# Two layers that alternate by unit on TensorE, and a weight matrix fetched from HBM instead of copied on chip

## The chip, the cores and the metric

One Trainium2 chip; the kernel runs on one of its cores. The metric is the device time of one execution in microseconds, lower is better. A core has five engines with queues of their own, TensorE (PE), VectorE (DVE), ScalarE (ACT), GpSimd (POOL) and SyncE (SP), which meet only at semaphores, and 16 DMA engines that move data for all of them.

## What is computed

A decoder layer over 64 sequences of 64 tokens of width 128: banded attention, cross attention in which each query keeps its 6 best keys per head, and a feed-forward part with 8 experts, each part followed by a layer norm. The change is in the feed-forward part alone:

```python
eid = jnp.argmax(x @ centroids.T, axis=-1)
alpha = jax.nn.sigmoid(jnp.sum(x * centroids[eid], axis=-1, keepdims=True))
xn = (x - mu) * jax.lax.rsqrt(var + EPS)
xln = xn * ln_g[eid] + ln_b[eid]
for e in range(E):                                   # E = 8, D = 128, F = 512
    h = jax.nn.relu(xln @ w1[e] + b1[e])
    ffn = ffn + onehot[:, e:e + 1] * (h @ w2[e] + b2[e])
out = x + alpha * ffn                                # then a last layer norm
```

All of it is float32.

## The kernel before

The first stage takes the 4096 tokens in 16 pairs of 128 through both attentions, finds each token's expert, and scatters the token's row by an indirect DMA into `slots`, a buffer in HBM in which each expert has a region of its own. VectorE then works out a table: which tile of 128 rows belongs to which expert and where it begins. The expert stage reads that table. It has 40 tiles, taken as 20 pairs of two units (u = 0, 1), each unit with one expert.

A pair passes through four steps in four turns of a pipeline written out by hand; turn i works on pair a = i (scale), b = i - 1 (hidden), c = i - 2 (result) and d = i - 3 (store). `pipeline` writes six turns out, puts the rest into a hardware loop of two turns a round, and drains in three. The order of each engine's queue is the order of the code:

- SyncE (`load_rows`, L375 to L388): reads the pair's two row numbers from `row_code`, and for each unit waits until the rows of the pair before last are used (`norm_done`, `res_done`), then fetches 128 rows into `g_in`. `g_in` has two buffers, by odd and even pair.
- VectorE (L935 to L986): g_norm(a), y_sb(c) for both units, g_out(d) for both, zz(c) for both, the statistics g_stats and g_mv (c), and g_ln_t(a). At the top of each round it reads the round's experts from `round_code`.
- TensorE (L1220 to L1250): second layer (c) of both units into `bank_v` and `bank_c`, first layer (b) of both units into `bank_s`, then the transposes of g_norm(a). The second layer waits for `ht_done`, the first for `gt_done` (g_ln_t) and `w1_done`.
- ScalarE (L667 to L690): the two small steps of the last norm (d), the eight Relu pieces h_t (b), and the copy of the two units' first-layer matrices out of `w1_sb`, which holds all 8 experts, into `w1_own` (`own_weights`, L661).
- GpSimd (L499 to L524): g_tok(c), the row numbers of the output, which has two buffers and waits until the stores that read the same buffer two pairs ago have landed (`stored`); the two indirect stores of g_out(d), here store 0 and store 1; then g_two and g_cols (a), whose `res_done` frees `g_in`.

The wait of g_tok and the two stores read so:

```python
after_alone(pool, (stored[odd][0], 16 * (c >> 1)), (stored[odd][1], 16 * (c >> 1)),
                  (res_done[0], c + 1), (res_done[1], c + 1))
pool.tensor_copy(g_tok[:, odd, :], g_cols[:, odd, :, TOK - D]).then_inc(tok_done, 1)
```

The experts' matrices w1, w2 and the bias b2 are loaded to the chip during the first stage, one expert with each of its last eight pairs (`load_expert`, L322).

Of the kernel before, what the change touches and what calls it, by code (L numbers as in the profile page):

```python
# [26 lines left out]
F32, I32, U32, BF16 = mybir.dt.float32, mybir.dt.int32, mybir.dt.uint32, mybir.dt.bfloat16  # L27
# [3 lines left out]
P = 128  # L31
# [9 lines left out]
EXPERTS, F = 8, 512  # L41
# [21 lines left out]
def build(nc, x, ctx, w_qkv, b_qkv, ln_w, ln_b, wq, bq, wk, bk, wv, bv, wo, bo,  # L63
          centroids, ffn_g, ffn_b, w1, b1, w2, b2, out, slots):
    es = ExitStack()
    with es:
        def sb(name, shape, dt=F32):
            return es.enter_context(nc.sbuf_tensor(name, shape, dt))
# [4 lines left out]
        def sem(name):  # L73
            return es.enter_context(nc.semaphore(name))
# [29 lines left out]
        b1_t = par_t[:, B1_AT:B1_AT + EXPERTS * FC]  # L104
        x_bias = par_t[:, X_BIAS_AT:X_BIAS_AT + 3]
        qk_bias = par_t[:, QK_BIAS_AT:QK_BIAS_AT + 2]
        w1_sb = sb("w1_sb", [P, EXPERTS, F])
        w2_sb = sb("w2_sb", [P, EXPERTS, FC * D])
        b2_sb = sb("b2_sb", [P, EXPERTS, D])

# [70 lines left out]
        two_codes = sb("two_codes", [1, ROUNDS + 1])  # L181
        round_code = sb("round_code", [1, ROUNDS], I32)
        row_code = sb("row_code", [1, EPAIRS], I32)

        g_in = sb("g_in", [P, 2, 2, ROW])
        g_norm = sb("g_norm", [P, 2, D])
        g_ln_t = sb("g_ln_t", [P, 2, P])
        w1_own = sb("w1_own", [P, 2, F])
        h_t = sb("h_t", [P, 2, F])
        g_two = sb("g_two", [P, 2, 2, D])  # L190
        g_cols = sb("g_cols", [P, 2, 2, ROW - D])
# [53 lines left out]
        pad_done, padded, list_step, tab_ps, table_done = (  # L245
            sem(n) for n in ("pad_done", "padded", "list_step", "tab_ps", "table_done"))

        norm_done, gt_ps, gt_done, w1_done, h_ps, ht_done, res_done, y_ps, y_done, zz_done = (
            [sem(f"{n}{u}") for u in range(2)]
            for n in ("norm_done", "gt_ps", "gt_done", "w1_done", "h_ps", "ht_done", "res_done", "y_ps", "y_done", "zz_done"))  # L250
        gbn_done, gmv_done, glnv_done, grstd_done, gout_done = (
            [sem(f"{n}{u}") for u in range(2)]
            for n in ("gbn_done", "gmv_done", "glnv_done", "grstd_done", "gout_done"))
        tok_done = sem("tok_done")

        g_arrived = [[sem(f"g_arrived{q}{u}") for u in range(2)] for q in range(2)]
        stored = [[sem(f"stored{q}{u}") for u in range(2)] for q in range(2)]

        def after(eng, what, n):

            if not (isinstance(n, int) and n <= 0):
                eng.wait_ge(what, n)  # L262
# [40 lines left out]
        KDIAG = 16 * (HEADS // 2)  # L303
        PAR_IN = 16 * 8
        LN_IN = 16 * 3
        EXPERT_IN = 16 * 3 * EXPERTS

        block = es.enter_context(nc.Block())

# [2 lines left out]
        def _(sp):  # L312
# [7 lines left out]
                sp.dma_start(c_in[:, odd], ctx[bass.ds(n * PAIR, PAIR), :].rearrange("(u p) d -> p u d", p=P)).then_inc(c_arrived[odd], 16)  # L320

            def load_expert(e):  # L322
                sp.dma_start(w1_sb[:, bass.ds(e, 1), :], w1[bass.ds(e, 1)].rearrange("e d f -> d e f")).then_inc(expert_in, 16)
                sp.dma_start(w2_sb[:, bass.ds(e, 1), :].rearrange("p e (c d) -> p (e c) d", c=FC),
                             w2[bass.ds(e, 1)].rearrange("e (c p) d -> p (e c) d", p=P)).then_inc(expert_in, 16)
                sp.dma_start(b2_sb[:, bass.ds(e, 1), :].rearrange("p e d -> p (e d)"),
                             b2[bass.ds(e, 1)].to_broadcast([P, D])).then_inc(expert_in, 16)
# [47 lines left out]
            def load_rows(n, odd, first=False):  # L375
                code = sp.value_load(row_code[0:1, bass.ds(n, 1)], min_val=0, max_val=2 ** (2 * R_BITS) - 1)
                rows_at = [(((code >> (R_BITS * u)) & (2 ** R_BITS - 1)) * P).with_bounds(max_val=EXPERTS * REGION)
                           for u in range(2)]
                if first:
                    for at in rows_at:  # L380
                        sp.compute_val(at)
                    sp.wait_ge(padded, 16 * (EXPERTS + 1))
                    sp.wait_ge(scattered, 16 * 2 * PAIRS)
                for u in range(2):

                    after_alone(sp, (norm_done[u], n - 1),
                                    (res_done[u], n - 1), also=[rows_at[u]])
                    sp.dma_start(g_in[:, odd, u, :], slots[bass.ds(rows_at[u], P), :]).then_inc(g_arrived[odd][u], 16)  # L388

            for n in range(4):  # L390
                load_rows(n, n % 2, n == 0)
            with sp.Fori(2, EPAIRS // 2) as r:
                for odd in range(2):
                    load_rows(2 * r + odd, odd)


        @block.gpsimd
# [135 lines left out]
        def _(act):  # L533
# [122 lines left out]

            pad_regions(act, range(EXPERTS // 2, EXPERTS))
            act.wait_ge(table_done, 2)
            act.wait_ge(expert_in, EXPERT_IN)

            def own_weights(n, u, expert):  # L661

                after_alone(act, (h_ps[u], n))
                act.activation(w1_own[:, u, :], w1_sb[:, bass.ds(expert, 1), :].rearrange("p e f -> p (e f)"),  # L664
                               ACT.Copy).then_inc(w1_done[u], 1)

            def expert_turn(i, on, odd, expert):  # L667
                scale, hidden, result, store = on
                a, b, d = i, i - 1, i - 3
                if store:  # L670
                    for u in range(2):
                        act.wait_ge(gmv_done[u], d + 1)
                        act.activation(g_lnv[:, u:u + 1], g_mv[:, u, 1:2], ACT.Ln, bias=EPS).then_inc(glnv_done[u], 1)
                        act.wait_ge(glnv_done[u], d + 1)
                        act.activation(g_rstd[:, u:u + 1], g_lnv[:, u:u + 1], ACT.Exp, scale=-0.5).then_inc(grstd_done[u], 1)
                if hidden:

                    own = [expert(odd, 1, u) for u in range(2)]
                    for e in own:
                        act.compute_val(e)  # L680
                for u in range(2):
                    if hidden:
                        after_alone(act, (y_ps[u], b),
                                         (h_ps[u], b + 1))
                        for k in range(FC):
                            act.activation(h_t[:, u, P * k:P * k + P], bank_s[:, u, P * k:P * k + P], ACT.Relu,  # L686
                                           bias=b1_t[:, bass.ds(own[u] * FC + k, 1)]).then_inc(ht_done[u], 1)
                if scale:
                    for u in range(2):
                        own_weights(a, u, expert(odd, 0, u))  # L690

            pipeline(act, expert_turn, EXPERT_STAGES, EPAIRS, EXPERT_STAGES + 2, lambda r: round_experts(act, r))

# [2 lines left out]
        def _(dve):  # L696
# [193 lines left out]
            def listed(instruction):  # L890
# [30 lines left out]
            by_pair = tab_row[:].rearrange("p c (n u) -> p c n u", u=2)  # L921
            listed(dve.scalar_tensor_tensor(out=pair_code[:, 2:2 + EPAIRS], in0=by_pair[:, 0, :, 1],
                                            scalar=float(2 ** E_BITS), in1=by_pair[:, 0, :, 0], op0=ALU.mult, op1=ALU.add))
            dve.scalar_tensor_tensor(out=row_code[:], in0=by_pair[:, 1, :, 1], scalar=float(2 ** R_BITS),
                                     in1=by_pair[:, 1, :, 0], op0=ALU.mult, op1=ALU.add).then_inc(table_done, 1)

# [8 lines left out]
            def expert_turn(i, on, odd, expert):  # L935
# [8 lines left out]
                if result:  # L944

                    own = [expert(odd, 2, u) for u in range(2)]
                    for e in own:
                        dve.compute_val(e)  # L948
                    for u in range(2):
                        after(dve, zz_done[u], c)  # L950
                        dve.wait_ge(y_ps[u], c + 1)
                        dve.tensor_tensor(y_sb[:, u, :], (bank_v, bank_c)[u][:, 0:D],  # L952
                                          b2_sb[:, bass.ds(own[u], 1), :].rearrange("p e f -> p (e f)"),
                                          ALU.add).then_inc(y_done[u], 1)
                if store:
                    for u in range(2):
                        after(dve, stored[1 - odd][u], 16 * (d >> 1))
# [2 lines left out]
                                          ALU.subtract, ALU.mult).then_inc(gout_done[u], 1)  # L960
                if result:
                    for u in range(2):

                        after(dve, gout_done[u], c)
                        dve.wait_ge(res_done[u], c + 1)
                        dve.wait_ge(y_done[u], c + 1)
                        dve.scalar_tensor_tensor(out=zz[:, u, :], in0=y_sb[:, u, :], scalar=g_cols[:, odd, u, GATE - D:GATE - D + 1],  # L967
                                                 in1=g_two[:, odd, u, :], op0=ALU.mult, op1=ALU.add).then_inc(zz_done[u], 1)
                    for u in range(2):
                        after_alone(dve, (zz_done[u], c + 1))  # L970
                        dve.bn_stats(g_stats[:, u, :], zz[:, u, :]).then_inc(gbn_done[u], 1)  # L971
# [20 lines left out]
        def _(pe):  # L992
# [227 lines left out]
            def expert_turn(i, on, odd, expert):  # L1220
# [7 lines left out]
                for u in range(2):  # L1228
                    if result:
# [4 lines left out]
                                                    w2_sb[:, bass.ds(own[u], 1), D * k:D * k + D].rearrange("p e d -> p (e d)"),  # L1234
                                                    start=(k == 0), stop=(k == FC - 1))
                        last.then_inc(y_ps[u], 1)
                for u in range(2):
                    if hidden:
                        after(pe, ht_done[u], FC * b)
                        pe.wait_ge(gt_done[u], b + 1)  # L1240
                        pe.wait_ge(w1_done[u], b + 1)
                        for k in range(FC):
                            last = nc.tensor.matmul(bank_s[:, u, P * k:P * k + P], w1_own[:, u, P * k:P * k + P],  # L1243
                                                    g_ln_t[:, u, :], start=True, stop=True)
                        last.then_inc(h_ps[u], 1)
                if scale:
# [33 lines left out]
```

## Time and profile before

| what | value |
|---|---|
| time, median of 3 runs | 399.86 us (399.15 to 400.43) |
| the profiled execution's own time | 400.47 us |
| its span, first to last instruction | 398.7 us |
| busy share PE, PEld, DVE, ACT, POOL | 82%, 61%, 79%, 64%, 39% |
| expert stage, first g_in issued to last store | 286.9 to 391.1 us |

A busy share is a mean over stages with different limits; a row of a stage says more. PE is a TensorE matmul, PEld its weight load. Each float32 matmul of the kernel shows as two in the rows. An engine's queue (SPq, POOLq) holds its waits, its register work and the issue of its DMAs, none of which counts as busy.

### The profile page before, as it was taken

How to read it: one execution, taken by the hardware profiler on the slowest of the kernel's cores; microseconds unless marked ns; L12 is line 12 of the kernel's file. 1: busy time of each engine (PE TensorE's matmuls, PEld its weight loads, DVE VectorE, ACT ScalarE, POOL GpSimd, SP SyncE). 2: the span in 40 equal slices, each digit the busy share in tenths (PEclk: the TensorE clock that was granted, in tenths of full speed). 3: DMA queues.
4: the chain of work that ended last, by engine and by line, in shares of the span. 5: the costliest groups of instructions: out<-in, count | busy, mean ns of one | idle time of the engine just before them, and what ended most of it. 6: DMA issues, size and time to landing. Idle time of an engine off the chain costs nothing. (4 is left out here: it accounts for less than half of the span.)

```text
span 398.7 us, 13210 instructions
## 1 busy us (share of the span) xinstructions
PE 326.8 (82%) x3364; PEld 243.3 (61%) x3396; DVE 314.7 (79%) x1550; ACT 256.3 (64%) x747; POOL 155.8 (39%) x364
## 2 busy tenths in 40 slices
PE   4568999999999999999999987774099999899930
PEld 3435576676675665665675654452089888888820
DVE  0458799999999999999999988634558888888850
ACT  1435777677687677678678766431139888888830
POOL 5611221441441441451351342121234777667661
PEclk9988999999999999999999999865569999999985
DMA  3121111111233233133133101000211212121100
GB/s 102 52 55 40 29 47 43 46 52 40 53 105 94 57 102 99 50 102 104 47 102 82 42 23 28 8 15 14 81 44 44 60 53 59 48 58 55 40 20 0
DMA packets 36272, 21.90 MB, mean 55 GB/s; under 512 B 5177, under 2 KB 34169, under 8 KB 36234
## 3 DMA queue, kind: packets, MB, share of 16 engines
q1 hardware_dynamic: 33316, 16.91, 16.4%
q0 software_dynamic: 2304, 4.27, 3.2%
q8 instruction: 16, 0.26, 0.3%
q10 hardware_dynamic: 614, 0.28, 0.2%
q14 instruction: 22, 0.18, 0.2%
HBM read 12.37 MB, written 5.39 MB: 45 GB/s over the span
## 5 line engine op out<-in xcount | busy, mean ns | idle before, releaser
L728 DVE MAX8 top<-bank_s 128x8 f32<-128x64 f32 x512 | 69.8, 211 | 7.9 <-PE bank_s L1010 7.9
L553 ACT ACTIVATE p_t<-bank_s 128x1024 f32<-128x1024 f32 x32 | 32.8, 1024 | 37.7 <-PE bank_s L1046 37.7
L686 ACT ACTIVATE h_t<-bank_s,par_t 128x128 f32<-128x128 f32 x160 | 43.6, 381 | 18.6 <-PE bank_s L1243 18.6
L481 POOL DMA_INDIRECT slots<-rows,slot x32 | 31.7, 990 | 56.2 <-DVE slot L870 51.3
L514 POOL DMA_INDIRECT out<-g_out,g_tok x40 | 39.9, 998 | 21.3 <-POOL g_tok L508 10.3
L459 POOL CAST parts<-top 128x16 bf16<-128x16 f32 x32 | 6.5, 202 | 105.3 <-DVE top L728 105.3
L1243 PE MATMUL bank_s<-g_ln_t,w_own 128*128 128x128 f32 x320 | 41.5, 285 | 0.6 <-DVE g_ln_t L985 0.5
L1243 PEld LDWEIGHTS bank_s<-g_ln_t,w_own 128*128 128x128 f32 x320 | 38.9, 199 | 2.5 <-issue 1.6
L734 DVE TENSOR_TENSOR out_of<-bank_s,top 128x1024 bf16<-128x1024 f32 x32 | 39.0, 1217 | 0.4
L1010 PE MATMUL bank_s<-k_diag,qx_t 64*64 64x512 f32 x256 | 36.4, 640 | 3.1 <-DMA k_diag<-kx_t 3.1
L1046 PEld LDWEIGHTS bank_s<-ident,prob 128*128 128x128 f32 x256 | 28.3, 144 | 16.0 <-ACT prob L559 15.6
L559 ACT ACTIVATE prob<-bank_s 128x1024 f32<-128x1024 f32 x32 | 32.6, 1019 | 5.9 <-PE bank_s L1037 5.5
L1046 PE MATMUL bank_s<-ident,prob 128*128 128x128 f32 x256 | 35.5, 283 | 0.3
L1233 PE MATMUL bank_v<-w_sb,h_t 128*128 x160 | 23.7, 293 | 5.4 <-ACT h_t L686 5.4
L664 ACT ACTIVATE w_own<-w_sb 128x512 f32 x40 | 23.8, 673 | 6.4 <-DVE round_code L930 6.4
L942 DVE TENSOR_SCALAR g_norm<-g_in 128x128 f32<-128x128 f32 x40 | 17.4, 511 | 11.2 <-issue 6.8
L1233 PEld LDWEIGHTS bank_v<-w_sb,h_t 128*128 128x128 f32 x160 | 20.5, 197 | 8.6 <-issue 8.5
L1175 PE MATMUL bank_s<-x_t,wqkv_sb 128*128 128x256 f32 x64 | 19.0, 421 | 5.2 <-ACT x_t L624 2.7
L1095 PE MATMUL bank_s<-p_t,v_diag 128*32 128x64 f32 x1024 | 18.4, 226 | 5.3 <-ACT p_t L553 5.2
L1095 PEld LDWEIGHTS bank_s<-p_t,v_diag 128*32 128x32 f32 x1024 | 16.2, 114 | 8.8 <-issue 8.8
L1233 PE MATMUL bank_c<-w_sb,h_t 128*128 x160 | 21.6, 278 | 0.0
L523 POOL TENSOR_TENSOR g_two<-g_in 128x128 f32<-128x128 f32 x40 | 16.3, 407 | 12.6 <-DMA g_in<-slots 6.8
(189 smaller groups left out, 789.4 us busy)
## 6 DMA issues: line engine op xcount, KB each, us to landing
k_diag<-kx_t SPq DMA_DIRECT2D x128, 32.0 KB, 2.0
w_sb<-in_L_ffn_w SPq DMA_DIRECT2D x16, 256.0 KB, 2.7
g_in<-slots SPq DMA_DIRECT2D x40, 66.0 KB, 1.8
x_in<-in_x SPq DMA_DIRECT2D x16, 128.0 KB, 2.8
c_in<-in_ctx SPq DMA_DIRECT2D x16, 128.0 KB, 2.1
out<-g_out,g_tok POOLq DMA_INDIRECT x40, 2.2
slots<-rows,slot POOLq DMA_INDIRECT x32, 2.3
b_sb<-in_L_ffn_b SPq DMA_DIRECT2D x8, 64.0 KB, 3.5
```

What stands on the lines that cost most here:

```text
L481: pool.indirect_dma_start(out=slots[:], out_offset=bass.IndirectOffsetOnAxis(ap=slot[:, u:u + 1], axis=0), in_=rows[:, u, :], in_offset=No ...
L514: pool.indirect_dma_start(out=out, out_offset=bass.IndirectOffsetOnAxis(ap=g_tok[:, 1 - odd, u:u + 1], axis=0), in_=g_out[:, 1 - odd, u, : ...
L553: act.activation(p_t[:, u].rearrange("p j q -> p (j q)"), bank_s[:, 2 * u:2 * u + 2, :].rearrange("p b n -> p (b n)"), ACT.Copy).then_inc( ...
L559: act.activation(prob[:, u].rearrange("p h k -> p (h k)"), bank_s[:, 2 * u:2 * u + 2, :].rearrange("p b n -> p (b n)"), ACT.Exp, scale=flo ...
L686: act.activation(h_t[:, u, P * k:P * k + P], bank_s[:, u, P * k:P * k + P], ACT.Relu, bias=b1_t[:, bass.ds(own[u] * FC + k, 1)]).then_inc( ...
L728: last = dve.max(top8[:, u, h, :], bank_s[:, 2 * u + h // (HEADS // 2), SEQ * (h % (HEADS // 2)):SEQ * (h % (HEADS // 2)) + SEQ])
L734: dve.tensor_tensor(out_of[:, u], of_unit(u), top8[:, u, :, TOP - 1:TOP].to_broadcast([P, HEADS, SEQ]), ALU.is_lt).then_inc(out_done[u], 1)
L1010: last = nc.tensor.matmul(bank_s[SEQ * q:SEQ * q + SEQ, 2 * u + c, :], qx_t[half, 1 - odd, P * u + SEQ * q:P * u + SEQ * q + SEQ], k_diag[ ...
L1046: last = nc.tensor.transpose(bank_s[:, 2 * u + j // 4, P * (j % 4):P * (j % 4) + P], flat[:, P * j:P * j + P], ident[:])
L1095: last = nc.tensor.matmul(bank_s[32 * t:32 * t + 32, 2, at:at + SEQ], v_diag[:, odd, 2 * u + q, 4 * b + t, :], p_t[:, u, 4 * b + t, SEQ * ...
L1233: last = nc.tensor.matmul((bank_v, bank_c)[u][:, 0:D], h_t[:, u, P * k:P * k + P], w2_sb[:, bass.ds(own[u], 1), D * k:D * k + D].rearrange ...
L1243: last = nc.tensor.matmul(bank_s[:, u, P * k:P * k + P], w1_own[:, u, P * k:P * k + P], g_ln_t[:, u, :], start=True, stop=True)
```

## The change

TensorE takes the second layer of unit 0, the first layer of unit 0, then the second and the first of unit 1. The copy of all eight w1 in `w1_sb` is gone, and with it ScalarE's copies: SyncE fetches each unit's matrix (256 KB) from HBM into `w1_own`, which gets two buffers, right behind the rows of the same pair (`load_weights`), when the first layer two pairs before has been computed. The matrices of pairs 0 and 1 are fetched ahead of the first rows. VectorE writes one more small table (`load_code`) and takes g_out ahead of y_sb, and y_sb and zz by unit.

```diff
-        w1_sb = sb("w1_sb", [P, EXPERTS, F])
+        load_code = sb("load_code", [1, EPAIRS], I32)
-        w1_own = sb("w1_own", [P, 2, F])
+        w1_own = sb("w1_own", [P, 2, 2, F])
+        w1_arrived = [sem(f"w1_arrived{q}") for q in range(2)]
-        EXPERT_IN = 16 * 3 * EXPERTS
+        EXPERT_IN = 16 * 2 * EXPERTS
...
             def load_expert(e):
-                sp.dma_start(w1_sb[:, bass.ds(e, 1), :], w1[bass.ds(e, 1)].rearrange("e d f -> d e f")).then_inc(expert_in, 16)
...
+            def load_weights(n, odd):
+                code = sp.value_load(load_code[0:1, bass.ds(n, 1)], min_val=0, max_val=2 ** (2 * E_BITS) - 1)
+                own = [(code >> (E_BITS * u)) & (EXPERTS - 1) for u in range(2)]
+                for u in range(2):
+                    after_alone(sp, (h_ps[u], n - 1), also=[own[u]])
+                    sp.dma_start(w1_own[:, odd, u, :], w1[bass.ds(own[u], 1)].rearrange("e d f -> d (e f)"))\
+                        .then_inc(w1_arrived[odd], 16)
+
+            for n in range(2):
+                load_weights(n, n % 2)
             for n in range(4):
                 load_rows(n, n % 2, n == 0)
+                if n > 1:
+                    load_weights(n, n % 2)
             with sp.Fori(2, EPAIRS // 2) as r:
                 for odd in range(2):
                     load_rows(2 * r + odd, odd)
+                    load_weights(2 * r + odd, odd)
...
-            act.wait_ge(expert_in, EXPERT_IN)
-            def own_weights(n, u, expert):
-                after_alone(act, (h_ps[u], n))
-                act.activation(w1_own[:, u, :], w1_sb[:, bass.ds(expert, 1), :].rearrange("p e f -> p (e f)"),
-                               ACT.Copy).then_inc(w1_done[u], 1)
...
-                if scale:
-                    for u in range(2):
-                        own_weights(a, u, expert(odd, 0, u))
...
+            dve.tensor_copy(load_code[:], pair_code[:, 2:2 + EPAIRS])
...
+                if store:
+                    (g_out of both units: moved here, ahead of y_sb)
+                if result:
                     for u in range(2):
                         after(dve, zz_done[u], c)
                         dve.wait_ge(y_ps[u], c + 1)
                         dve.tensor_tensor(y_sb[:, u, :], ...).then_inc(y_done[u], 1)
-                if store:
-                    (g_out of both units)
-                if result:
-                    for u in range(2):
                         after(dve, gout_done[u], c)
                         dve.wait_ge(res_done[u], c + 1)
                         dve.wait_ge(y_done[u], c + 1)
...
                         last.then_inc(y_ps[u], 1)
-                for u in range(2):
                     if hidden:
                         after(pe, ht_done[u], FC * b)
                         pe.wait_ge(gt_done[u], b + 1)
-                        pe.wait_ge(w1_done[u], b + 1)
+                        pe.wait_ge(w1_arrived[1 - odd], 32 * ((b >> 1) + 1))
                         for k in range(FC):
-                            last = nc.tensor.matmul(bank_s[:, u, P * k:P * k + P], w1_own[:, u, P * k:P * k + P],
+                            last = nc.tensor.matmul(bank_s[:, u, P * k:P * k + P], w1_own[:, 1 - odd, u, P * k:P * k + P],
                                                     g_ln_t[:, u, :], start=True, stop=True)
```

## Rows read from the trace of the kernel before

**Rows 1.** Steady stretch: us, busy us (count) by engine, clock, DMA share, GB/s.
```profile
300.00:375.00 75.00, 69.61 (x566) 64.75 (x565) 64.69 (x230) 63.05 (x234) 51.67 (x108) 1.00 0.19 54
```

**Rows 2.** Waits of 300 to 375: us in total, times, longest us.
```profile
POOL out L514 <- POOL g_tok L508: 8.9, 15, 0.7
POOL g_tok L508 <- POOL g_cols L524: 6.1, 15, 0.4
PE bank_v L1233 <- ACT h_t L686: 5.2, 12, 0.8
```

**Rows 3.** GpSimd in order of time: start, us, engine, line [idle before, releaser].
```profile
303.21 1.01 POOL L514 DMA_INDIRECT out<-g_out,g_tok  x1 [3.97 <-DVE g_out L959]
...
332.32 0.98 POOL L514 DMA_INDIRECT out<-g_out,g_tok  x1 [0.30 <-issue]
...
333.64 0.22 POOL L524 COPY g_cols<-g_in 128x4 f32<-128x4 f32 x1
...
334.77 0.28 POOL L508 CAST g_tok<-g_cols 128x2 uint32<-128x2 f32 x1 [0.41 <-POOL g_cols L524]
335.63 1.02 POOL L514 DMA_INDIRECT out<-g_out,g_tok  x1 [0.59 <-POOL g_tok L508]
336.95 1.02 POOL L514 DMA_INDIRECT out<-g_out,g_tok  x1 [0.30 <-issue]
337.99 0.41 POOL L523 TENSOR_TENSOR g_two<-g_in 128x128 f32<-128x128 f32 x1
...
381.86 1.01 POOL L514 DMA_INDIRECT out<-g_out,g_tok  x1 [0.67 <-POOL g_tok L508]
383.17 0.98 POOL L514 DMA_INDIRECT out<-g_out,g_tok  x1 [0.30 <-issue]
385.47 0.18 POOL L508 CAST g_tok<-g_cols 128x2 uint32<-128x2 f32 x1 [1.32 <-issue]
```

**Rows 4.** A wait in GpSimd's queue (ns, start); landing of 305 to 383's 34 stores.
```profile
L262 POOLq EVENT_SEMAPHORE  x1: 2238/2238/2238, 332.4 to 332.4; - x1
...
DMA to landing us min/median/max: 2.1/2.3/2.3
```

**Rows 5.** VectorE and TensorE in order of time, one turn and the next.
```profile
333.75 0.28 DVE L952 TENSOR_TENSOR y_sb<-bank_v,b_sb 128x128 f32<-128x128 f32 x1
...
334.15 0.59 DVE L959 TENSOR_SCALAR g_out<-zz,g_mv,g_rstd 128x128 f32<-128x128 f32 x2
...
335.18 0.47 DVE L971 BATCH_NORM_STATS2 g_stats<-zz 128x6 f32<-128x128 f32 x2
...
336.15 0.73 DVE L985 TENSOR_SCALAR g_ln_t<-bank_s,par_t 128x128 f32<-128x128 f32 x2
...
336.67 2.02 PE L1243 MATMUL bank_s<-g_ln_t,w_own 128*128 128x128 f32 x16
...
337.71 1.28 DVE L959 TENSOR_SCALAR g_out<-zz,g_mv,g_rstd 128x128 f32<-128x128 f32 x2
```

**Rows 6.** ScalarE's copies: busy us, mean ns, then idle before them.
```profile
L664 ACT ACTIVATE w_own<-w_sb 128x512 f32 x40 | 23.8, 673 | 6.4 <-DVE round_code L930 6.4
```

**Rows 7.** SyncE's queue: list reads (ns min/median/max, first and last), row loads, a wait.
```profile
L376 SPq TENSOR_LOAD <-row_code x5: 268/273/289, 285.7 to 294.8; - x5
...
286.87 3.29 SPq L388 DMA_DIRECT2D g_in<-slots  x4
...
L388 SPq DMA_DIRECT2D g_in<-slots x2: 338/340/342, 289.1 to 289.8; - x2
...
SPq L262 <- POOL g_cols L524: 6.9, 3, 2.4
```

**Rows 8.** VectorE's first instruction of the stage, in order of time.
```profile
288.73 0.34 DVE L942 TENSOR_SCALAR g_norm<-g_in 128x128 f32<-128x128 f32 x1 [3.02 <-DMA g_in<-slots]
```

**Rows 9.** Windows with expert loads, then other loads; landing of that store, issued 100.2.
```profile
141.00:141.50 0.50, 0.47 (x4) 0.34 (x3) 0.50 (x1) 0.49 (x3) 0.27 (x2) 1.00 0.94 354
...
100.50:101.00 0.50, 0.50 (x5) 0.45 (x6) 0.50 (x3) 0.12 (x1) 0.50 (x1) 1.00 0.69 202
...
DMA to landing us min/median/max: 3.1/3.1/3.1
```

More of the change, by code:

```diff
@@ L246, in build @@
             sem(n) for n in ("pad_done", "padded", "list_step", "tab_ps", "table_done"))
-        norm_done, gt_ps, gt_done, w1_done, h_ps, ht_done, res_done, y_ps, y_done, zz_done = (
+        norm_done, gt_ps, gt_done, h_ps, ht_done, res_done, y_ps, y_done, zz_done = (
             [sem(f"{n}{u}") for u in range(2)]
-            for n in ("norm_done", "gt_ps", "gt_done", "w1_done", "h_ps", "ht_done", "res_done", "y_ps", "y_done", "zz_done"))
+            for n in ("norm_done", "gt_ps", "gt_done", "h_ps", "ht_done", "res_done", "y_ps", "y_done", "zz_done"))
         gbn_done, gmv_done, glnv_done, grstd_done, gout_done = (
@@ L948, in expert_turn @@
                         dve.compute_val(e)
-                    for u in range(2):
[L950 to L954, printed above, removed]
                 if store:
@@ L962, in expert_turn @@
                     for u in range(2):
+                        after(dve, zz_done[u], c)
+                        dve.wait_ge(y_ps[u], c + 1)
+                        dve.tensor_tensor(y_sb[:, u, :], (bank_v, bank_c)[u][:, 0:D],
+                                          b2_sb[:, bass.ds(own[u], 1), :].rearrange("p e f -> p (e f)"),
+                                          ALU.add).then_inc(y_done[u], 1)
                         after(dve, gout_done[u], c)
```

## The prediction

> **What bounds the kernel now.** The change touches only the last stage, in which 20 pairs of token tiles go through their experts (about 286 to 391 us of the span), so I read that stage alone. First the busy times of its steady part [rows 1]: PE 69.6 of 75 us, DVE 64.7, ACT 63.1, POOL 51.7. By these TensorE is the fullest engine and GpSimd the emptiest. The waits say otherwise [rows 2]. The gap that the change is aimed at is there: TensorE waits 5.2 us for ScalarE's h_t. But GpSimd's waits name only GpSimd itself: its stores wait for g_tok and g_tok waits for g_cols, 15 times each at 0.6 and 0.4 us.
>
> Next GpSimd's instructions in order of time [rows 3]. One pair is g_tok, store 0, store 1, then g_two and g_cols for both units, then g_tok again. The first store of pair 0 (303.21) waits for VectorE's g_out; from it to that of pair 17 (381.86) there are 17 steps of 4.63 us. What is the 0.41 us before g_tok? By the code g_tok overwrites the row numbers that the stores of the turn before read, so it waits for `stored`, that is until store 1 has landed. The semaphore row agrees [rows 4]: GpSimd's queue sits 2.24 us in one wait that begins at 332.4 and so ends at 334.64, just ahead of g_tok at 334.77; store 1 went out at 332.32, and stores land 2.1 to 2.3 us after their start. In the drain nothing else is left to wait for, and g_tok still starts only 2.30 us after store 1 (383.17 to 385.47). So the stage runs at the pace of a loop on GpSimd's own queue: from store 1 by its landing to g_tok 2.45, to store 0 0.86, to store 1 1.32, 4.63 together. No TensorE and no ScalarE instruction is in it. VectorE goes at the same pace because GpSimd holds it up: its two g_out take 0.59 us in one turn and 1.28 in the next, in which they meet POOL's store 1 and g_two (336.95 to 338.40) [rows 3, 5].
>
> **Change by part.** *ScalarE's copies go.* 40 of 0.67 us, 23.8 us [rows 6]. ScalarE has 12 of 75 us idle [rows 1] and is not in the loop: 0 us. If it were, 23.8 us over 20 pairs, 1.2 us per pair, would be the most.
>
> *TensorE's order.* The same matmuls; the first layer of unit 0 moves ahead of the second layer of unit 1. It starts some 1.0 us earlier (half of the 2.02 us that two units take [rows 5]) and with it h_t, so the 5.2 us of waits [rows 2] can go: 16 pairs, 0.33 each. In exchange it asks for g_ln_t of unit 0 1.0 us earlier. In the shown turn g_ln_t starts at 336.15 and the first layer at 336.67, right behind it; so TensorE will wait there for up to 1 us, and behind that wait stands the second layer of unit 1, for which VectorE's y_sb then waits. That circle is: g_ln_t 0.4, one first-layer unit 1.0, one second-layer unit 1.0, some 0.2 of handing over, y_sb 0.3, zz 0.3, from the statistics to the next g_ln_t 0.97 (335.18 to 336.15 [rows 5]), about 4.2 us. It is under 4.63: 0 us, with little to spare.
>
> *VectorE's order.* Now g_out, then y_sb and zz of one unit, then of the other. Today the six steps from the first y_sb to the statistics take 1.43 us, 0.24 each, because none needs the one before [rows 5]. Then each zz waits for its y_sb to end, 0.28 and the handing on, so some 0.1 us twice per pair. VectorE has 0.7 us (1.28 less 0.59) of stalls per two pairs in which to hide it, so I take 0; bounds 0 and 17 x 0.2 = 3.4 us.
>
> *SyncE's queue at the start.* This is the piece I am surest of. SyncE now fetches four matrices (pairs 0 and 1) before the first rows are asked for. Today the list of rows is read at 285.7 and the first g_in goes out at 286.87; the next pair's goes out at 289.1, 2.2 us later, which is one step: the list read and decoded, two issues some 0.7 apart [rows 7]. VectorE has been idle for 3.02 us when the first g_in lands (288.73 [rows 8]), and the other engines wait for it in turn. A matrix step has the same list read and two issues, with a shorter address: 2.0 to 2.2 us. Two of them come first: 4.0 to 4.4. The data need no more: a matrix of 256 KB keeps the 16 DMA engines busy some 0.75 us (354 GB/s at 0.94 share [rows 9]), four take 3 us and run beside the issues. I take 4.1, bounds 3 and 5. Nothing covers it, as nothing else is ready. The new cast to load_code adds one small operation ahead of it, 0.2 us, as long as the small copy g_cols takes [rows 3].
>
> *SyncE's queue in the loop.* SyncE waits 2.3 us per pair (6.9 over 3) for g_cols [rows 7]; the new step takes 2.0 to 2.2 of that, so the next rows could be some tenths late. g_in has landed some tenths of a us before g_norm asks (it lands 1.86 after its issue). 0 us, but the margin is gone.
>
> *The transfers in the loop.* 512 KB more per pair, 1.5 us of all 16 engines in every 4.6, where now the share is 0.19 [rows 1]. When do they run? In the shown turn g_cols of unit 0 ends at 333.86 [rows 3]; SyncE issues two row loads 0.7 apart, reads the list, 1.2, and issues the two matrices at about 336 and 336.7; they move some 1.2 us after that, 337.2 to 338.7 (an estimate: g_in, a quarter of the size, has landed 1.86 after its issue). Store 1 of that turn starts at 336.95 and moves in its second us, so they meet, in the one transfer whose landing is in the loop. What does that cost? No row shows matrices meeting a steady store. From below: the stores beside g_in alone land in 2.1 to 2.3 us [rows 4], cost 0. From above: a store that met other loads at 0.69 share landed in 3.1 [rows 9], cost 0.8. A store held up moves the next one back, away from the matrices, so it limits itself; I take 0.2, nearer to the rows of this stage. Over 17 steps: 3.4 us, bounds 0 and 13.6. The Trainium skill ("DMA: Bandwidth & Descriptors", section "Queues, rings and completion order") has each DMA engine alternate between queues packet by packet, and says a semaphore's increment "lands only after every earlier write from that SDMA engine, across its queues". By that rule a store that moves behind a whole matrix lands up to 0.75 us late, 12.8 us over the 17 steps; the row at 3.1 us points the same way.
>
> *The stage before.* Eight 256 KB loads and their issues go from it. They were loaded long before this stage needed them: 0.
>
> **Sum.** The profiled execution took 400.47 us (span 398.7, 1.8 around it), 0.6 over the median of 399.86. 400.47 + 4.1 + 0.2 + 3.4 = 408.2; off the median 407.6. I say 407.5, slower.
>
> **Rivals.** *A, the start alone.* The matrices miss store 1, the loop stays at 4.63: 399.9 + 4.3 = 404.2. For it: 34 steady stores within 0.2 us. Against it: by the sum above the two transfers fall into the same microsecond.
> *B, the loop gets a new pace.* The matrices hold store 1 by 0.5 us or more, or SyncE's queue (2.3 + 2.2 = 4.5 us of work per pair) or VectorE's longer circle takes over and falls in with GpSimd's stalls: 0.6 per pair, 17 x 0.6 + 4.3 = 14.5, so 414.4.
> *C, faster.* TensorE sets the pace after all, and GpSimd's constant gaps only follow it. Then the 0.33 us per pair come back: 20 x 0.33 = 6.6 us less, 4.3 more at the start, 397.6. It decides from 0.22 us per pair on (4.3 / 20). For it: TensorE's 93% [rows 1]. Against: no GpSimd wait on VectorE in 15 pairs [rows 2]. The Trainium skill ("Perfetto Trace Analysis", section "Identifying the Most-Contended Engine") would relieve first the engine with the highest occupancy, for TensorE by its weight loads: 64.8 of 75 us here, still beside DVE's 64.7. By that rule the time would be that of this rival; the row of GpSimd's waits is why I give it little.
> *D, nothing.* The first rows are gated by something later than SyncE's queue and the loop is unmoved: 400.
>
> **Numbers.** Forecast 0.47 (its own range 405 to 411), A 0.18, B 0.18, C 0.10, D 0.07. About 0.3% is what a measurement of this kernel can tell from no change; so from C faster 0.10, from D same 0.07, and slower 0.83. The range leaves out C and the upper part of B, since 17 steps of 0.8 are possible but far: 400 to 415.
>
> **What would show it.** The first g_in issued near 291 and the first g_norm near 293 (start). Stores of the steady turns landing in 2.4 to 2.6 us, the first store to that of pair 17 in 17 x 4.83 = 82 us instead of 78.7 (loop). TensorE idle before the first layer of unit 0, released by g_ln_t; its wait for h_t gone; ScalarE idle 1.2 us more per pair. I am wrong if the steady step falls below 4.6, if GpSimd begins to wait for g_out, which makes VectorE the pace, or if the first g_in still goes out before 288.

## The result and the profile after

The changed kernel takes 412.78 us (median of 4 runs, 411.16 to 414.40) against 400.14 us for the kernel before on the same chip (399.15 to 400.57, 4 runs): ratio 1.0312, 95% interval 1.0270 to 1.0353. The change makes the kernel slower by 12.6 us, as forecast in sign (407.5, range 400 to 415), but by 5 us more than forecast.

The profiled execution took 412.25 us, its span 410.5, so 11.8 us more than the span of 398.7 before. First the start of the stage, in order of time by engine: start, us, engine, line, operation.

```profile
286.60 3.31 SPq L395 DMA_DIRECT2D w_own<-in_L_ffn_w  x4
291.06 4.91 SPq L388 DMA_DIRECT2D g_in<-slots  x6
...
292.91 0.35 DVE L946 TENSOR_SCALAR g_norm<-g_in 128x128 f32<-128x128 f32 x1 [7.12 <-DMA g_in<-slots]
```

The four matrices go out at 286.60, where the first rows went out before, and the first rows at 291.06 instead of 286.87 [rows 7]. VectorE's first g_norm comes 4.18 us later than in [rows 8], after 7.12 us of idling.

Next the steady loop, GpSimd in order of time. The first fence has the first store of pair 0, one turn, and the first store of pair 17 with what follows it.

```profile
305.89 1.01 POOL L527 DMA_INDIRECT out<-g_out,g_tok  x1 [2.87 <-DVE g_out L957]
...
316.55 1.02 POOL L527 DMA_INDIRECT out<-g_out,g_tok  x1 [0.66 <-POOL g_tok L521]
317.87 0.97 POOL L527 DMA_INDIRECT out<-g_out,g_tok  x1 [0.30 <-issue]
318.86 0.42 POOL L536 TENSOR_TENSOR g_two<-g_in 128x128 f32<-128x128 f32 x1
...
319.72 0.18 POOL L537 COPY g_cols<-g_in 128x4 f32<-128x4 f32 x1
322.43 0.19 POOL L521 CAST g_tok<-g_cols 128x2 uint32<-128x2 f32 x1 [2.54 <-issue]
323.28 1.01 POOL L527 DMA_INDIRECT out<-g_out,g_tok  x1 [0.66 <-POOL g_tok L521]
...
393.63 1.01 POOL L527 DMA_INDIRECT out<-g_out,g_tok  x1 [0.66 <-POOL g_tok L521]
394.95 0.97 POOL L527 DMA_INDIRECT out<-g_out,g_tok  x1 [0.31 <-issue]
```

From 305.89 to 393.63 there are 17 steps of 5.16 us, where [rows 3] had 4.63. The order in a turn is the old one, and the place that grew is the idle time before g_tok: 2.54 us here, 0.41 in [rows 3]. Store 1 left at 317.87; the trace gives its landing, and then that of the 31 stores from 312 to 390 (us, least, median, greatest).

```profile
DMA to landing us min/median/max: 4.4/4.4/4.4
...
DMA to landing us min/median/max: 2.3/3.0/4.4
```

317.87 plus 4.4 is 322.3, just ahead of g_tok at 322.43. In [rows 4] no store of the loop took over 2.3. What moved in those microseconds is in the windows (us, width, busy us by engine, clock, DMA share, GB/s), the last one the steady stretch:

```profile
319.00:319.50 0.50, 0.50 (x7) 0.50 (x6) 0.50 (x2) 0.19 (x1) 0.50 (x3) 1.00 1.09 414
319.50:320.00 0.50, 0.50 (x7) 0.50 (x6) 0.50 (x2) 0.50 (x3) 0.40 (x2) 1.00 0.99 365
320.00:320.50 0.50, 0.50 (x7) 0.50 (x7) 0.50 (x3) 0.46 (x2) 0.00 (x0) 1.00 0.83 291
...
310.00:385.00 75.00, 60.45 (x497) 56.59 (x496) 59.70 (x207) 44.01 (x178) 46.84 (x100) 1.00 0.50 147
```

Two matrices pass the DMA engines at 291 to 414 GB/s while store 1's bytes are on their way; over the whole stretch the share rose from 0.19 to 0.50 [rows 1]. Every engine is less busy in 75 us than before, ScalarE by 19: no engine has become the limit by its work. The waits of 310 to 385 say who waits (us in total, times, longest):

```profile
PE bank_s L1244 <- DVE g_ln_t L987: 13.7, 14, 1.4
POOL out L527 <- POOL g_tok L521: 10.0, 15, 0.7
POOL g_tok L521 <- POOL g_cols L537: 7.5, 10, 1.0
POOL g_tok L521 <- issue: 6.5, 4, 2.5
POOL g_tok L521 <- DMA out<-g_out,g_tok: 0.4, 1, 0.4
```

TensorE's wait for h_t in [rows 2] is gone, and it now waits for g_ln_t, 13.7 us instead of 5.2. GpSimd still waits for nobody but itself and its stores: g_tok stands 14.4 us idle in 15 turns (7.5, 6.5 and 0.4), where [rows 2] had 6.1.

So the 11.8 us of span come from: the first g_norm 4.2 later; from there to the first store 12.98 us instead of 14.48, 1.5 back; the 17 steps 87.74 instead of 78.65, 9.1; from pair 17's first store to the end 16.87 instead of 16.84. The 9.1 is not spread evenly: the first three turns (305.89 to 323.28) take 17.39 where three old steps take 13.88, 3.5 more; the other 14 take 5.02 each.

### The profile page after: what moved, and what is told of

Read it like the earlier page. It is cut to its first block and busy times, and to the rows that moved or that the text cites. A ratio compares the mean times of both kernels' runs of the same rounds, so it can differ in the third digit from the quotient of the medians.

```text
span 410.5 us, 13325 instructions
## 1 busy us (share of the span) xinstructions
PE 325.7 (79%) x3364; PEld 243.5 (59%) x3396; DVE 316.2 (77%) x1551; ACT 239.4 (58%) x707; POOL 155.8 (38%) x364
## 5 line engine op out<-in xcount | busy, mean ns | idle before, releaser
L692 ACT ACTIVATE h_t<-bank_s,par_t 128x128 f32<-128x128 f32 x160 | 45.7, 368 | 49.8 <-PE bank_s L1244 49.8
L1244 PE MATMUL bank_s<-g_ln_t,w_own 128*128 128x128 f32 x320 | 45.5, 288 | 15.4 <-DVE g_ln_t L987 13.9
L1244 PEld LDWEIGHTS bank_s<-g_ln_t,w_own 128*128 128x128 f32 x320 | 40.4, 198 | 18.9 <-issue 18.4
L946 DVE TENSOR_SCALAR g_norm<-g_in 128x128 f32<-128x128 f32 x40 | 13.4, 380 | 14.5 <-DMA g_in<-slots 8.2
L1177 PE MATMUL bank_s<-x_t,wqkv_sb 128*128 128x256 f32 x64 | 19.9, 438 | 5.0 <-ACT x_t L637 2.5
L1235 PE MATMUL bank_v<-w_sb,h_t 128*128 x160 | 21.9, 280 | 0.3 <-DVE y_sb L963 0.2
L1235 PEld LDWEIGHTS bank_v<-w_sb,h_t 128*128 128x128 f32 x160 | 19.5, 191 | 1.4 <-issue 1.0
L598 ACT ACTIVATE kx_t<-bank_a,bk_row,odd_row 128x256 f32<-128x256 f32 x32 | 16.4, 571 | 5.9 <-PE bank_a L1074 5.9
```

The lines of the kernel that those rows point to most:

```text
L1235: last = nc.tensor.matmul((bank_v, bank_c)[u][:, 0:D], h_t[:, u, P * k:P * k + P], w2_sb[:, bass.ds(own[u], 1), D * k:D * k + D].rearrange ...
```

## The experiments

My theory after the result was the one on record with another size: GpSimd's loop over the landing of its stores sets the pace, and the matrices lengthen the landing. The main rival was that TensorE's longer circle (g_ln_t, first layer, second layer, y_sb, zz, statistics) is the new pace. A step below is always from the first store of pair 0 to that of pair 17, divided by 17; landings are those of 310 to 385 unless said otherwise. Each kernel is compared with the kernel before, run beside it.

**The two halves apart.** *order_alone* is the kernel before with the two new orders, TensorE's and VectorE's, and with ScalarE's copies kept:

```diff
 # PE, second layer of unit u, then
-                for u in range(2):
                     if hidden:   # first layer of unit u, in the same loop now
 # DVE: y_sb moved behind g_out and in front of zz, unit by unit
```

> The new orders of TensorE and VectorE, with ScalarE's copies and the resident matrices kept; no fetch. Store loop (the theory: the pace is store 1, its landing, g_tok, store 0; the change made the landing slower): landings stay at 2.2 to 2.3 us, the step stays at 4.63 us, and the fill may gain the 1.5 us that the changed kernel showed from first rows to first store, so 398 to 400.5. Longer circle (the rival: VectorE's chained y_sb and zz and TensorE's wait for g_ln_t set the 5.16 us step): 17 x 0.5 more, about 408.

Measured: 406.39 us, ratio 1.0153 (1.0100 to 1.0205); step 4.95, landings 2.2 in the median. The expectation of no loss missed. The waits of 310 to 385:

```profile
POOL out L514 <- DVE g_out L953: 14.4, 14, 1.5
PE bank_s L1240 <- ACT w_own L664: 13.6, 15, 0.9
```

With the first layer asked for earlier, TensorE waits for ScalarE's copy in every turn, and GpSimd for VectorE. That the copies set the 4.95 is not shown: VectorE's own waits in that view are 6.0 us at the reading of its list, 0.4 and 0.2, none of them for TensorE, and the same orders without the copies still take 4.80 (small_fetch, below). So the orders alone lose 6.1 us with the landings as they were, and the losses of the two halves can't be added up.

*fetch_alone* is the changed kernel with the two old orders put back:

```diff
 # PE
+                for u in range(2):
                     if hidden:
 # DVE: the loop of y_sb back in front of g_out
```

> The fetch by SyncE with the old orders of TensorE and VectorE. Store loop: start 4.2 us later, step about 5.1 to 5.2 with landings near 3 us, and none of the fill's gain: 412 to 415. Longer circle: the step stays at 4.63 and only the start is paid: 404.

Measured: 412.93 us, ratio 1.0316 (1.0272 to 1.0360); step 5.16, landings 2.2 to 4.1, median 3.0. That is the whole loss, with none of the reordering. The fetch is enough to make it; the orders add nothing on top. One part of the expectation missed: from the first g_norm to the first store it takes 12.91 us, so it has the gain of the change there.

**The traffic.** *small_fetch* and *half_fetch* are the changed kernel with 16 and 256 of a matrix's 512 columns fetched, from pair 2 on; every DMA, wait and instruction stays, and the rest of the first layer runs on columns fetched earlier, so that part of the result is left out.

```diff
-                    sp.dma_start(w1_own[:, odd, u, :], w1[bass.ds(own[u], 1)]...
+                    cols = F if isinstance(n, int) and n < 2 else 16      # half_fetch: 256
+                    sp.dma_start(w1_own[:, odd, u, 0:cols], w1[bass.ds(own[u], 1), :, 0:cols]...
```

> The changed kernel, but from pair 2 on each fetch brings only 16 of the 512 columns of its matrix (8 KB instead of 256 KB): the same queue work and waits without the traffic; the rest of the first layer uses old columns, so that part of the computation is left out. Store loop: landings back to 2.3 us, step 4.63, so only the start and the fill remain: 400 + 4.2 - 1.5 = 402.7. SyncE's queue (a second rival: the longer work per pair delays rows) or the longer circle: the step stays near 5.16 and the time near 412.

> The changed kernel, but from pair 2 on each fetch brings 256 of the 512 columns (128 KB; the other half of the first layer uses old columns, so that part is left out). Traffic by amount: landings between 2.3 and 3.0, step between 4.80 and 5.16, about 4.95: 409.5. If only the presence of a large fetch counts: 412.8. If half a matrix fits beside the store: 406.9.

Measured: small_fetch 406.88 us, ratio 1.0175 (1.0127 to 1.0223), step 4.80, landings 2.1 to 2.6, median 2.2. half_fetch 407.40, ratio 1.0197 (1.0144 to 1.0250), step 4.82, landings 2.2 to 3.0, median 2.6. Fewer bytes shorten the landing and the step; the number of DMAs doesn't set it. But the step stops at 4.80, not at 4.63, and with half the bytes it is there already; so small_fetch came out between what was expected of the store loop and of its rivals, and half_fetch near the case in which half a matrix fits beside the store. VectorE of small_fetch in order of time shows what holds it:

```profile
341.13 0.73 DVE L988 TENSOR_SCALAR g_ln_t<-bank_s,par_t 128x128 f32<-128x128 f32 x2
...
343.24 0.28 DVE L964 TENSOR_TENSOR y_sb<-bank_v,b_sb 128x128 f32<-128x128 f32 x1
...
344.77 0.48 DVE L974 BATCH_NORM_STATS2 g_stats<-zz 128x6 f32<-128x128 f32 x2
...
345.68 0.73 DVE L988 TENSOR_SCALAR g_ln_t<-bank_s,par_t 128x128 f32<-128x128 f32 x2
347.22 0.60 DVE L947 TENSOR_SCALAR g_norm<-g_in 128x128 f32<-128x128 f32 x2 [0.82 <-issue]
...
350.77 0.73 DVE L988 TENSOR_SCALAR g_ln_t<-bank_s,par_t 128x128 f32<-128x128 f32 x2
```

g_ln_t returns after 4.55 us, then after 5.09, by turns, 4.82 in the mean. The longer turn has a pause of 0.82 us before g_norm in which VectorE waits for no tile, where by the code the next round's experts are read from the list. TensorE's waits for g_ln_t stay at 10.6 us, and VectorE's lines among the waits of 310 to 385 name no other engine:

```profile
DVE g_norm L947 <- issue: 5.9, 8, 0.9
...
DVE y_sb L964 <- issue: 0.2, 1, 0.2
```

So there is a second limit, at 4.80, under the 5.16 of the store loop. It is not the rival's circle as I had drawn it, through TensorE: the others wait for VectorE, and VectorE for its list and, some 0.13 us twice per pair, for its own y_sb.

**The store's landing taken out of the loop.** Here g_tok's block moves behind the two stores, so that the wait for the landing of the stores of the turn before has a turn's time; nothing else changes. *before_tok* does it to the kernel before, *after_tok* to the changed one, *fetch_tok* to fetch_alone.

```diff
-                if result:
-                    after_alone(pool, (stored[odd][0], ...), (stored[odd][1], ...), ...)
-                    pool.tensor_copy(g_tok[:, odd, :], ...)
                 if store:
                     ...
+                if result:
+                    after_alone(pool, (stored[odd][0], ...), (stored[odd][1], ...), ...)
+                    pool.tensor_copy(g_tok[:, odd, :], ...)
```

> The kernel before, with GpSimd's g_tok moved behind the two stores, so that it waits for stores of a turn earlier and no landing is in the loop. Store loop: GpSimd's own work remains (two stores 1.31 apart, 0.98, g_tok, g_two and g_cols, about 4.3 us), the step falls to what the next engine allows, 4.3 to 4.5: 394 to 398. If TensorE or VectorE set the pace of the kernel before: no change, 400.

> The changed kernel with g_tok moved behind the two stores. Store loop: the slow landings no longer set the step; what is left is the circle of the two new orders as the run with small fetches showed it, 4.80 us: 412.8 - 17 x 0.36 = 406.7. If the traffic delays rows or matrices themselves and not only the stores, the step stays near 5.16: 412.

> The fetch with the old orders of TensorE and VectorE, and g_tok behind the two stores, so that no landing is in GpSimd's loop. Store loop: step near the 4.42 us of the kernel before with the same move, 412.9 - 17 x 0.73 = 400.5. If the traffic itself slows the stage (rows or matrices late): step 4.8 or more, 407 and up.

Measured: before_tok 396.37 us, ratio 0.9906 (0.9870 to 0.9941), step 4.42, faster than both kernels. after_tok 406.74, ratio 1.0172 (1.0129 to 1.0215), step 4.81. fetch_tok 400.69, ratio 1.0023 (0.9996 to 1.0050), step 4.46. In before_tok GpSimd in order of time goes

```profile
341.79 1.01 POOL L507 DMA_INDIRECT out<-g_out,g_tok  x1 [1.18 <-DVE g_out L959]
343.11 0.97 POOL L507 DMA_INDIRECT out<-g_out,g_tok  x1 [0.30 <-issue]
344.07 0.20 POOL L516 CAST g_tok<-g_cols 128x2 uint32<-128x2 f32 x1
```

g_tok starts as store 1 ends, and store 0 waits for g_out: GpSimd now waits for VectorE, 10.1 us in 310 to 385, and for no landing. What holds VectorE at 4.42 was not followed further. In after_tok the stores land late as before, and the step falls all the same; the stores of 310 to 385 (24 of the 32 have a landing in the trace) and two waits:

```profile
L520 POOL DMA_INDIRECT out<-g_out,g_tok x32: 967/996/1028, 311.1 to 384.9; - x32
...
DMA to landing us min/median/max: 2.2/3.1/3.6
```

```profile
POOL out L520 <- DVE g_out L957: 16.7, 16, 2.0
PE bank_s L1244 <- DVE g_ln_t L987: 11.3, 14, 1.2
```

Late landings with no step behind them: it is the wait on the landing that cost, not the traffic as such. What is left, 4.81, is the limit of small_fetch again. fetch_tok has the full traffic and neither the new orders nor the wait, and shows no loss: its loop gains 0.16 us per pair (4.63 less 4.46), 2.8 over 17 steps, against a start that is 4 us late. Its stores land late too: the trace's row gives 2.2 to 2.5, but only for 9 of 34, all of them store 0 of every other pair; by the semaphore events that the trace has of the others, store 1 lands 2.9 to 3.5 us after its start while matrices are fetched.

**Where the 4.80 comes from.** *after_tok* and *fetch_tok* have the same fetch, the same queue on SyncE and no landing in the loop, and differ in the two orders alone: 4.81 against 4.46. So the orders make the second limit. Two runs take the orders apart. *small_old* is small_fetch with both old orders, *small_pe* with VectorE's old order alone.

```diff
 # small_old: small_fetch, and on PE
+                for u in range(2):
                     if hidden:
 # small_old and small_pe: on DVE the loop of y_sb back in front of g_out
```

> Small fetches (16 of 512 columns from pair 2 on, the rest of the first layer on old columns) with the old orders of TensorE and VectorE. If the new orders made the 4.80 us step of the run with small fetches: step 4.63, 406.9 - 17 x 0.17 = 404. If SyncE's longer queue made it: step 4.80, 407.

> Small fetches (as before, part of the first layer left on old columns) with TensorE's new order and VectorE's old one. If TensorE's alternation makes the circle (g_ln_t, first layer of unit 0, second of unit 1, y_sb): step 4.75 to 4.85, 406 to 407.5. If VectorE's y_sb and zz by unit makes it: step 4.63, 404.

Measured: small_old 405.31 us, ratio 1.0177 (1.0107 to 1.0246), step 4.72: 4.6 in most turns, with two long ones of 5.43 and 5.27. That lies between the expectations; the other 15 turns average 4.64, the old pace. small_pe 413.95, ratio 1.0349 (1.0300 to 1.0399), step 5.12, and both expectations missed. Its waits of 310 to 385:

```profile
POOL out L528 <- DVE g_out L964: 17.9, 15, 1.3
...
PE bank_s L1247 <- DVE g_ln_t L990: 13.9, 13, 1.2
DVE y_sb L957 <- PE bank_c L1238: 10.0, 14, 1.4
```

With the old order VectorE stands at y_sb of unit 1, which TensorE now delivers a unit later, while g_out queues behind it. Here the circle through TensorE is real. So TensorE's order on its own lengthens the step to 5.12, and VectorE's new order gives back 0.32 us per pair of it (5.12 less 4.80).

*before_tok_dve* asks what VectorE's order costs where GpSimd waits for VectorE: before_tok with the new order on VectorE.

```diff
 # before_tok, and on DVE: y_sb moved behind g_out and in front of zz, unit by unit
```

> The kernel before, with g_tok behind the two stores and VectorE's new order, TensorE's order and the copies kept. If VectorE's earlier g_out lets GpSimd's stores start earlier: step below 4.42, 393 to 396. If its chained y_sb and zz are only longer: step 4.5 to 4.65, 397 to 400.

Measured: 401.14 us, ratio 1.0024 (0.9997 to 1.0052), step 4.68, just above the second expectation, with GpSimd waiting 16.1 us for g_out in 310 to 385. That is 0.25 us per pair over before_tok: the price of 0.1 twice per pair was about right. It is most of the way from 4.42 to the 4.80 of small_fetch; at the 5.16 of the change it doesn't show, as fetch_alone takes the same time.

**The start.** *rows_first* lets SyncE fetch the rows of each pair before its matrices. *after_start* moves the first four matrices to ScalarE's queue.

```diff
 # rows_first
-            for n in range(2):
-                load_weights(n, n % 2)
             for n in range(4):
                 load_rows(n, n % 2, n == 0)
-                if n > 1:
-                    load_weights(n, n % 2)
+                load_weights(n, n % 2)
 # after_start: SyncE's first loop removed; ScalarE, after act.wait_ge(table_done, 2)
+            for n in range(2):
+                code = act.value_load(load_code[0:1, n:n + 1], ...)
+                ... act.dma_start(w1_own[:, n, u, :], ...).then_inc(w1_arrived[n], 16)
```

> The changed kernel with each pair's rows fetched ahead of its matrices from the first pair on. Queue at the start: first g_norm back at 288.7; the first layer then waits for matrices issued near 288.8 and 289.5, landed near 292.3, so it starts some 2 us earlier than in the changed kernel: 410.8. If the start is not worth its delay (the rest of the stage takes it up): 412.8.

> The changed kernel, but the four matrices of pairs 0 and 1 are issued by ScalarE's queue, so that SyncE begins with the rows. Queue at the start: first g_in back near 287, 4.2 us earlier, 408.6, or 407 to 410 with what the fill gives or takes. If the transfers of the four matrices and not their issue held the rows, g_in still lands near 291: 412.

Measured: rows_first 411.01 us, ratio 1.0290 (1.0243 to 1.0337). From the list (round_code) to the first store it takes 19.1 us, the change 20.3 and the kernel before 17.7; so the order of the requests is worth 1.2 us, less than the 4.2 by which the first rows are late. Its time is 1.8 us under the change's, and the intervals overlap. after_start 413.81, ratio 1.0341 (1.0292 to 1.0391): no gain in time, where 408.6 was expected of the queue and 412 of the transfers. SyncE and then VectorE's first instruction in order of time, and SyncE's wait of 280 to 300:

```profile
289.10 3.29 SPq L388 DMA_DIRECT2D g_in<-slots  x4
...
292.11 0.35 DVE L951 TENSOR_SCALAR g_norm<-g_in 128x128 f32<-128x128 f32 x1 [6.06 <-DMA g_in<-slots]
```

```profile
SPq L388 <- DMA slots<-pad_rows: 1.9, 1, 1.9
```

The queue is free, yet the rows go out at 289.10, not at 287, because SyncE waits 1.9 us for the padding stores: beside the matrices one of these takes 3.9 us to land (280 to 290), in the kernel before 2.2 at most. It is the same pattern as in the loop, in another place: beside the matrices a store lands late for which something waits. The rows are late as well: the first lands 3.0 us after its issue (289.10 to 292.11), 1.86 in the kernel before. From the list to the first store after_start takes 19.1 us, so the start does gain 1.1; the loop loses it again, at a step of 5.32, above the 5.16 of the change. Store 1 lands later in it, 2.95 us in the mean against 2.79; why is open.

## Why the prediction was right in sign and too small

- **What sets the pace: right.** The loop over the landing of the stores on GpSimd. before_tok takes the landing out of it and gains 0.20 us per pair; after_tok gains 0.35. Where this loop sets the step, the step is the mean landing of store 1 over the 17 turns plus 2.37 us, within 0.01: 2.26 and 4.63 before, 2.79 and 5.16 in the change, 2.78 and 5.16 in fetch_alone, 2.77 and 5.14 in rows_first, 2.95 and 5.32 in after_start.
- **The start: right in its cost; "Nothing covers it" was not.** First g_in at 291.06 (near 291 was named), first g_norm 4.18 us late (4.1 + 0.2). after_start shows that the queue is not the only reason: moved off it, the same matrices still go with a late padding store and late rows. And 1.5 us of the delay come back before the first store (below).
- **The transfers in the loop: the step that failed, by its size.** I took 0.2 us per pair, 3.4 in all; it measured 0.53, 9.1 in all. Of the two rows that bounded it, 2.3 and 3.1 us, I went near the lower. Store 1, whose landing is in the loop, lands in 2.7 in the median of 310 to 385, against 2.2 before, and in 4.4 at most; both stores together have a median of 3.0, but store 0 lands before store 1. The reason that I gave for a small value, that "A store held up moves the next one back, away from the matrices, so it limits itself", is seen in the rows, but it limits the cost at 0.5 us and not at 0.2. SyncE's and then GpSimd's rows of the change, for the turn with 317.87 and the next:

```profile
317.15 1.07 SPq L395 DMA_DIRECT2D w_own<-in_L_ffn_w  x2
...
322.48 0.33 SPq L395 DMA_DIRECT2D w_own<-in_L_ffn_w  x1
```

```profile
324.60 0.97 POOL L527 DMA_INDIRECT out<-g_out,g_tok  x1 [0.31 <-issue]
```

Store 1 goes out 0.72 us after the first matrix of its turn and lands in 4.4 us; the next store 1 goes out 2.12 us after its matrix and lands in 2.3. The one after that is back at 0.81 and 3.0. The swing dies down, and the later turns stand near 1.2 us, with landings near 2.7. That the place beside the matrices makes the difference is read from these rows; no run moved it alone.

- **TensorE's order: 0 held, but only because the store loop was slower still.** The way from one g_ln_t to the next is 4.82 in the mean (small_fetch), not 4.2. My sum went through TensorE and left out that VectorE's queue is as full: with the new order it takes 2.11 us from g_ln_t to the first y_sb, 1.53 for y_sb and zz of both units, one behind the other, and 0.91 from the statistics to the next g_ln_t, 4.55 together (341.13 to 345.68). The pause of 0.82 us at the reading of the list, every second turn, brings the rest. At 4.80 this limit lies above the old pace of 4.63, so had the transfers cost nothing, the loop would have gone at 4.80, as small_fetch does. The two limits are a maximum and not a sum: fetch_alone without the new orders takes the same time. TensorE's wait for g_ln_t and the end of its wait for h_t came as described.
- **SyncE's queue in the loop: 0, held in the change.** VectorE waits once for g_in in 310 to 385, 0.9 us. With the old orders the rows do come late, 6.5 us in 11 waits (fetch_alone), at the same step.
- **ScalarE's copies: 0, right** for the change as a whole. ScalarE's busy time in 75 us fell by 19 us, and the pace did not follow. With the old orders and the landing out of the loop they don't show either: 4.42 with them (before_tok), 4.46 without (fetch_tok). With the new orders order_alone is 0.15 us per pair above small_fetch, which may be theirs.
- **VectorE's order: 0 held for the same reason as TensorE's.** It costs 0.25 us per pair where GpSimd waits for VectorE (before_tok_dve), a little above the 0.2 that I took as the most.
- **What I did not see: 1.5 us come back while the pipeline fills.** The second layer's first use runs at the higher clock. The windows of before, a TensorE row of before in order of time, and then the same two views of the change:

```profile
290.00:295.00 5.00, 4.54 (x21) 4.37 (x21) 1.62 (x5) 1.52 (x6) 1.26 (x6) 0.50 0.30 71
295.00:300.00 5.00, 5.00 (x42) 4.97 (x40) 3.58 (x14) 3.41 (x12) 1.14 (x5) 0.90 0.08 22
```

```profile
294.64 1.73 PE L1233 MATMUL bank_v<-w_sb,h_t 128*128 x8
```

```profile
295.00:300.00 5.00, 5.00 (x32) 5.00 (x32) 1.77 (x5) 2.29 (x8) 0.96 (x5) 0.68 0.35 99
```

```profile
294.68 3.72 PE L1244 MATMUL bank_s<-g_ln_t,w_own 128*128 128x128 f32 x16 [0.30 <-DVE g_ln_t L987]
...
298.46 1.06 PE L1235 MATMUL bank_v<-w_sb,h_t 128*128 x8
```

The stage began on TensorE at a granted clock of 0.50 (1.2 GHz) in both kernels. Eight matmuls of the second layer took 1.73 us before and 1.06 after. That would be 0.7 of the 1.5; another part may be ScalarE's, whose g_rstd no longer stands behind two copies (1.20 us at 300.40 in the kernel before). No run tested either. What the runs do show is that the gain comes with the fetch and not with the orders: from the first g_norm to the first store fetch_alone takes 12.91 us, order_alone 14.77.

- **The rivals.** A (404.2) was too small, D (400) saw no change, and C (397.6) had the wrong sign. The result lies near B's 414.4, and by B's first mechanism, store 1 held by 0.5 us or more. The Trainium skill's rule on the most contended engine ("Perfetto Trace Analysis", section "Identifying the Most-Contended Engine") puts the engine with the highest occupancy first; it stood beside C. In this stage the runs point elsewhere: 19 us less work on ScalarE gained nothing, and a wait moved on the emptiest engine, GpSimd (51.7 of 75 us busy), gained 4 us. No run made TensorE's own work smaller.

The Trainium skill ("DMA: Bandwidth & Descriptors", section "Queues, rings and completion order") says that a store's increment waits for earlier writes on its DMA engines, whatever their queue. The landings agree in direction: 3.0 us in the median with matrices beside them, 2.2 in small_fetch. The largest delay, 4.4 less 2.3, is 2.1 us, more than the 0.75 of one matrix and also more than the 1.5 of two, so the price of 0.75 was no upper bound.

## What to carry to other kernels

Before adding traffic, look for the waits that hang on the landing of a store, and price them with the row in which a store has met other loads too, and not near the quiet rows alone (0.8 and 0 here; 0.53 measured); if a reordering takes the landing off the pacing loop (here one block moved behind the stores, 0.9906, interval 0.9870 to 0.9941), make it first. A loop's limits are a maximum: work out each engine's own queue as well as each circle, over every kind of turn, list readings included, because the one just under the present pace is the next one to show. Busy shares said little about the pace here, where the loop ran through a DMA; what the emptiest engine waited for said more.

## What the runs showed of the hardware that I had not expected

- A 64 KB store that lands in 2.1 to 2.3 us beside the row loads alone lands in 2.6 in the median beside two 128 KB loads per turn (half_fetch), and in 3.0 beside two of 256 KB, at most 4.4 (the change). Of the second store of a turn alone the medians are 2.2, 2.4 and 2.7.
- The landing goes with the moment at which the store goes out: in the change 4.4 us where store 1 went 0.72 us after the first load's issue, 2.3 where it went 2.12 us after. In the steady turns of fetch_tok, where it goes within 0.6 us of that issue, it lands in 2.9 to 3.5.
- The higher clock of TensorE (1.0, 2.4 GHz) was there at the stage's first second layer in the change, after one first layer of 3.72 us at the lower; in the kernel before that second layer still ran at the lower (1.73 us against 1.06).
